# One norm scale on GpSimd for two row tiles (four in the first layer) in a four-layer graph network

### Which function is being tuned?

```python
h = jnp.maximum(_layernorm(x, axis=-1), 0.0)
x = x + _L0_gnn_ref(h, adj, ...)   # layer 1: edge weights adj * exp(leaky_relu), two hops
h = jnp.maximum(_layernorm(x, axis=-1), 0.0)
x = x + _L1_gnn_ref(h, adj, ...)   # layer 2: exp(tanh) weights times adj, A @ x @ w
h = jnp.maximum(_layernorm(x, axis=-1), 0.0)
x = x + _L2_gnn_ref(h, adj, adj, ...)   # layer 3: attention, 8 heads, mask 2 * adj
h = jnp.maximum(_layernorm(x, axis=-1), 0.0)
x = x + _L3_gnn_ref(h, adj, L3_gnn_W)   # layer 4: mean over neighbours, concat, matmul
return x

def _layernorm(x, axis=-1, eps=1e-05):
    m = jnp.mean(x, axis=axis, keepdims=True)
    v = jnp.var(x, axis=axis, keepdims=True)
    return (x - m) / jnp.sqrt(v + eps)
```

### What does the change do?

The part rstd no longer stands once for each tile: rstd0 makes the scales of all four tiles in one pair of GpSimd instructions, and rstd1, rstd2 and rstd3 make those of two tiles each. Each waits for the statistics of its last tile. In the list the first rstd of each pair, with the norm and turn_h parts that need it where they stood too early, stands further back.

```diff
 ORDER (cut: the stretches around the norm of layer 4, of layer 3 and of layer 1)
-    stats3:1:2 turn:31:2 p_copy:31:2 t_exp:0:1 y_low:3:1 weight:3:2 var3:0:2 rstd3:0:2 t_exp:1:1 alpha1:0:1
-    t_pre:2:1 t_tanh:3:1 norm3:0:2 t_exp:2:1 t_pre:3:1 var3:1:2 stats0:0:0 var0:0:0 alpha1:1:1 stats0:1:0
-    a_high1:0:1 alpha1:2:1 a_low1:0:1 t_exp:3:1 ctx:3:2 a_high1:1:1 out2:1:2 alpha1:3:1 turn_h3:0:2 a_high1:2:1
-    a_low1:1:1 a_low1:2:1 rstd0:0:0 a_high1:3:1 a_low1:3:1 rstd3:1:2 x_out2:1:2 stats3:2:2 var3:2:2 agg1:0:1
-    stats3:3:2 rstd3:2:2 norm3:1:2 var3:3:2 inv2:0:1 scale2:0:1 agg1:1:1 var0:1:0 rstd3:3:2 turn_h3:1:2
-    norm3:2:2 x2:0:1 norm3:3:2 stats0:2:0 turn_h3:2:2 turn_h3:3:2 stats2:0:1 agg1:2:1 inv2:1:1 high3:0:2
+    stats3:1:2 turn:31:2 p_copy:31:2 t_exp:0:1 y_low:3:1 weight:3:2 var3:0:2 t_exp:1:1 alpha1:0:1 t_pre:2:1
+    t_tanh:3:1 t_exp:2:1 t_pre:3:1 var3:1:2 stats0:0:0 var0:0:0 alpha1:1:1 stats0:1:0 a_high1:0:1 alpha1:2:1
+    a_low1:0:1 t_exp:3:1 ctx:3:2 a_high1:1:1 out2:1:2 alpha1:3:1 a_high1:2:1 a_low1:1:1 a_low1:2:1 a_high1:3:1
+    a_low1:3:1 rstd3:0:2 norm3:0:2 turn_h3:0:2 x_out2:1:2 stats3:2:2 var3:2:2 agg1:0:1 stats3:3:2 norm3:1:2
+    var3:3:2 inv2:0:1 scale2:0:1 agg1:1:1 var0:1:0 rstd3:1:2 turn_h3:1:2 norm3:2:2 x2:0:1 norm3:3:2 stats0:2:0
+    turn_h3:2:2 turn_h3:3:2 stats2:0:1 agg1:2:1 inv2:1:1 high3:0:2 var0:2:0 high3:1:2 scale2:1:1 low3:0:2
...
-    scale2:2:1 z:1:2 rstd2:0:1 rstd0:1:0 x2:2:1 var2:1:1 rstd2:1:1 stats2:2:1 inv2:3:1 norm2:0:1 scale2:3:1
-    var2:2:1 x2:3:1 stats2:3:1 rstd2:2:1 var2:3:1 z:2:2 z_copy:0:2 z:3:2 z_copy:1:2 norm2:1:1 turn_h2:0:1
-    turn_h2:1:1 rstd2:3:1 norm2:2:1 stats0:3:0 z_copy:2:2 z_copy:3:2 turn_h2:2:1 norm2:3:1 turn_h2:3:1 adj3:0:2
-    var0:3:0 norm0:0:0 adj3:1:2 norm0:1:0 adj3:2:2 mix3:0:2 adj3:3:2 turn_adj:0:0 high2:0:1 low2:0:1 high2:1:1
-    rstd0:2:0 low2:1:1 x3:0:2 adj_copy:0:0 rstd0:3:0 qk:0:1 norm0:2:0 qk:1:1 turn_h0:0:0 norm0:3:0 turn_h0:1:0
+    low3:1:2 x2:1:1 var2:0:1 stats2:1:1 inv2:2:1 agg1:3:1 z:0:2 scale2:2:1 z:1:2 x2:2:1 var2:1:1 rstd2:0:1
+    stats2:2:1 inv2:3:1 norm2:0:1 scale2:3:1 var2:2:1 x2:3:1 stats2:3:1 var2:3:1 z:2:2 z_copy:0:2 z:3:2
+    z_copy:1:2 norm2:1:1 turn_h2:0:1 turn_h2:1:1 rstd2:1:1 norm2:2:1 stats0:3:0 z_copy:2:2 z_copy:3:2
+    turn_h2:2:1 norm2:3:1 turn_h2:3:1 adj3:0:2 var0:3:0 adj3:1:2 adj3:2:2 mix3:0:2 adj3:3:2 turn_adj:0:0
+    high2:0:1 low2:0:1 high2:1:1 low2:1:1 x3:0:2 adj_copy:0:0 rstd0:0:0 norm0:0:0 norm0:1:0 qk:0:1 norm0:2:0
...
+def rstd_tiles(layer, i):
+
+    return slice(0, NT) if layer == 0 else slice(2 * i, 2 * i + 2)
...
-        minus_half = sb("minus_half", [P, 1])
+        minus_half = sb("minus_half", [P, NT])
...
                     layer = int(name[-1])
-                    pool.wait_ge(done[f"var{layer}"], at(f"var{layer}", i, g))
-                    pool.tensor_scalar(var_eps[:, layer, i:i + 1], mean_var[layer][:, i, 1:2], LN_EPS, 0.0, ALU.add, ALU.add)\
-                        .then_inc(s_eps, 1)
+                    mine = rstd_tiles(layer, i)
+                    pool.wait_ge(done[f"var{layer}"], at(f"var{layer}", mine.stop - 1, g))
+                    pool.tensor_scalar(var_eps[:, layer, mine], mean_var[layer][:, mine, 1:2].rearrange("p t o -> p (t o)"),
+                                       LN_EPS, 0.0, ALU.add, ALU.add).then_inc(s_eps, 1)
                     eps += 1
                     pool.wait_ge(s_eps, eps)
-                    pool.tensor_tensor(rstd[layer][:, i:i + 1], var_eps[:, layer, i:i + 1], minus_half[:, :], ALU.pow)\
+                    pool.tensor_tensor(rstd[layer][:, mine], var_eps[:, layer, mine], minus_half[:, mine], ALU.pow)\
                         .then_inc(done[name], 1)
...
-                    dve.wait_ge(done[f"rstd{layer}"], at(f"rstd{layer}", i, g))
+                    dve.wait_ge(done[f"rstd{layer}"], at(f"rstd{layer}", 0 if layer == 0 else i // 2, g))
```

More of the change, by code:

```diff
@@ L45 @@
-    stats3:3:2 rstd3:2:2 norm3:1:2 var3:3:2 inv2:0:1 scale2:0:1 agg1:1:1 var0:1:0 rstd3:3:2 turn_h3:1:2
-    norm3:2:2 x2:0:1 norm3:3:2 stats0:2:0 turn_h3:2:2 turn_h3:3:2 stats2:0:1 agg1:2:1 inv2:1:1 high3:0:2
-    var0:2:0 high3:1:2 scale2:1:1 low3:0:2 low3:1:2 x2:1:1 var2:0:1 stats2:1:1 inv2:2:1 agg1:3:1 z:0:2
-    scale2:2:1 z:1:2 rstd2:0:1 rstd0:1:0 x2:2:1 var2:1:1 rstd2:1:1 stats2:2:1 inv2:3:1 norm2:0:1 scale2:3:1
-    var2:2:1 x2:3:1 stats2:3:1 rstd2:2:1 var2:3:1 z:2:2 z_copy:0:2 z:3:2 z_copy:1:2 norm2:1:1 turn_h2:0:1
@@ L50 @@
-    turn_h2:1:1 rstd2:3:1 norm2:2:1 stats0:3:0 z_copy:2:2 z_copy:3:2 turn_h2:2:1 norm2:3:1 turn_h2:3:1 adj3:0:2
-    var0:3:0 norm0:0:0 adj3:1:2 norm0:1:0 adj3:2:2 mix3:0:2 adj3:3:2 turn_adj:0:0 high2:0:1 low2:0:1 high2:1:1
-    rstd0:2:0 low2:1:1 x3:0:2 adj_copy:0:0 rstd0:3:0 qk:0:1 norm0:2:0 qk:1:1 turn_h0:0:0 norm0:3:0 turn_h0:1:0
-    turn_h0:2:0 mix3:1:2 turn_h0:3:0 q_out:0:1 mix3:2:2 k_out:0:1 deg:0:0 x_bias:0:1 turn_adj:1:0 x3:1:2
-    high0:0:0 x3:2:2 mix3:3:2 high0:1:0 adj_copy:1:0 x3:3:2 q_low:0:1 turn_adj:2:0 adj_copy:2:0 k_low:0:1
@@ L55 @@
[L55 to L79, removed]
@@ L80 @@
-    turn:18:1 x1:2:0 turn:19:1 p_copy:17:1 negate:23:1 mask:24:1 inverse:22:1 hop2:3:0 p_copy:18:1 p_copy:19:1
[L81 to L88, removed]
+    stats3:1:2 turn:31:2 p_copy:31:2 t_exp:0:1 y_low:3:1 weight:3:2 var3:0:2 t_exp:1:1 alpha1:0:1 t_pre:2:1
@@ new lines @@
+    qk:1:1 turn_h0:0:0 norm0:3:0 turn_h0:1:0 turn_h0:2:0 mix3:1:2 turn_h0:3:0 q_out:0:1 mix3:2:2 k_out:0:1
+    deg:0:0 x_bias:0:1 turn_adj:1:0 x3:1:2 high0:0:0 x3:2:2 mix3:3:2 high0:1:0 adj_copy:1:0 x3:3:2 q_low:0:1
+    turn_adj:2:0 adj_copy:2:0 k_low:0:1 low0:0:0 low0:1:0 score:0:1 turn_adj:3:0 mask:0:1 negate:0:1 g_c:0:0
+    exp:0:1 mask:1:1 negate:1:1 mask:2:1 mask:3:1 exp:1:1 g_c:1:0 inverse:0:1 adj_copy:3:0 g_bias:0:0 g_bias:1:0
+    negate:2:1 g_c:2:0 score:1:1 negate:3:1 mask:4:1 scale:0:1 inverse:1:1 exp:2:1 qk:2:1 g_c:3:0 turn:0:1
@@ new lines @@
+    g_bias:2:0 exp:3:1 mask:5:1 mask:6:1 scale:1:1 g_ab:0:0 turn:1:1 g_bias:3:0 negate:4:1 negate:5:1 q_out:1:1
+    negate:6:1 inverse:2:1 exp:4:1 exp:5:1 p_copy:0:1 scale:2:1 mask:7:1 si:0:0 exp:6:1 inverse:3:1 g_ab:1:0
+    q_low:1:1 x_bias:1:1 g_copy:0:0 si_copy:0:0 inverse:4:1 p_copy:1:1 score:2:1 inverse:5:1 e_pre:0:0 e_pre:1:0
+    g_copy:1:0 e_exp:0:0 g_low:0:0 scale:3:1 mask:8:1 inverse:6:1 scale:4:1 g_low:1:0 alpha0:0:0 e_pre:2:0
+    mask:9:1 e_exp:1:0 turn:2:1 g_ab:2:0 qk:3:1 negate:7:1 turn:3:1 mask:10:1 turn:4:1 g_ab:3:0 scale:5:1 v:0:1
@@ new lines @@
+    e_exp:2:0 a_high0:0:0 alpha0:1:0 a_low0:0:0 e_pre:3:0 mask:11:1 k_out:1:1 p_copy:2:1 negate:8:1 g_copy:2:0
+    p_copy:3:1 alpha0:2:0 e_exp:3:0 a_high0:1:0 k_low:1:1 g_low:2:0 a_high0:2:0 alpha0:3:0 a_low0:1:0 negate:9:1
+    g_copy:3:0 p_copy:4:1 a_low0:2:0 negate:10:1 a_high0:3:0 scale:6:1 v_out:0:1 g_low:3:0 exp:7:1 a_low0:3:0
+    inverse:7:1 turn:5:1 negate:11:1 p_copy:5:1 v:1:1 score:3:1 mask:12:1 scale:7:1 exp:8:1 turn:6:1 deg:1:0
+    hop1:0:0 hop1:1:0 v_out:1:1 sum1:0:0 exp:9:1 sum1:1:0 hop1:2:0 turn:7:1 inv1:0:0 inverse:8:1 scale:8:1
@@ new lines @@
+    mask:13:1 mix1:0:0 mask:14:1 inv1:1:0 inverse:9:1 sum1:2:0 exp:10:1 x_bias:2:1 exp:11:1 negate:12:1
+    inverse:10:1 u_high:0:0 negate:13:1 scale:9:1 p_copy:6:1 mix1:1:0 mask:15:1 inv1:2:0 negate:14:1 turn:8:1
+    hop1:3:0 inverse:11:1 negate:15:1 dinv:0:1 mix1:2:0 u_low:0:0 exp:12:1 sum1:3:0 scale:10:1 inv1:3:0
+    p_copy:7:1 p_copy:8:1 exp:13:1 u_high:1:0 score:4:1 turn:9:1 u_high:2:0 inverse:12:1 exp:14:1 mask:16:1
+    mix1:3:0 scale:11:1 inverse:13:1 turn:10:1 u_high:3:0 weight:0:1 turn:11:1 u_low:1:0 x_bias:3:1 u_low:2:0
@@ new lines @@
+    mask:17:1 exp:15:1 p_copy:9:1 u_low:3:0 mask:18:1 negate:16:1 ctx:0:1 inverse:14:1 exp:16:1 p_copy:10:1
+    negate:17:1 mask:19:1 inverse:15:1 scale:12:1 hop2:0:0 p_copy:11:1 deg:2:0 exp:17:1 inverse:16:1 negate:18:1
+    scale:13:1 mix2:0:0 scale:14:1 scale:15:1 negate:19:1 turn:12:1 x1:0:0 scale:16:1 p_copy:12:1 score:5:1
+    exp:18:1 turn:13:1 hop2:1:0 inverse:17:1 mask:20:1 mask:21:1 inverse:18:1 exp:19:1 stats1:0:0 negate:20:1
+    mix2:1:0 var1:0:0 negate:21:1 turn:14:1 turn:15:1 scale:17:1 mask:22:1 inverse:19:1 mask:23:1 x1:1:0
@@ new lines @@
+    scale:18:1 exp:20:1 inverse:20:1 p_copy:13:1 turn:16:1 hop2:2:0 scale:19:1 turn:17:1 p_copy:14:1 stats1:1:0
+    score:6:1 negate:22:1 mix2:2:0 exp:21:1 inverse:21:1 scale:20:1 var1:1:0 p_copy:15:1 exp:22:1 p_copy:16:1
+    turn:18:1 x1:2:0 turn:19:1 p_copy:17:1 negate:23:1 mask:24:1 inverse:22:1 hop2:3:0 p_copy:18:1 p_copy:19:1
+    scale:21:1 stats1:2:0 mask:25:1 rstd1:0:0 mask:26:1 mix2:3:0 negate:24:1 exp:23:1 var1:2:0 turn:20:1
+    inverse:23:1 mask:27:1 x1:3:0 negate:25:1 scale:22:1 stats1:3:0 var1:3:0 turn:21:1 exp:24:1 scale:23:1
@@ new lines @@
+    negate:26:1 norm1:0:0 inverse:24:1 turn:22:1 p_copy:20:1 weight:1:1 turn:23:1 norm1:1:0 rstd1:1:0 norm1:2:0
+    exp:25:1 p_copy:21:1 exp:26:1 p_copy:22:1 ctx:1:1 negate:27:1 turn_h1:0:0 norm1:3:0 p_copy:23:1 turn_h1:1:0
```

(10 more changed lines are left out.)

### What does the profiler show before the change?

The page is one execution under the profiler, slowest core; times in us unless marked ns, Lnnn a source line. Parts: engine busy times, 40 slices in busy tenths (PEclk is TensorE's granted clock), DMA queues, the critical chain, the costliest instruction groups (busy, mean ns, idle before and its releaser), DMA issues.

```text
span 1622.5 us, 34761 instructions
## 1 busy us (share of the span) xinstructions
PE 1497.5 (92%) x11932; PEld 1248.7 (77%) x11932; DVE 1225.3 (76%) x3961; ACT 1184.1 (73%) x2771; POOL 732.5 (45%) x1607
## 2 busy tenths in 40 slices
PE   6698998989989898998989989898998989989887
PEld 5577887878878687887878878787887878878765
DVE  6677787877778677786877778687786877778663
ACT  4379495986949679495976949679494976949673
POOL 0146363453635436363453636435363453636352
PEclk9799999999999999999999999999999999999999
DMA  5001001010100101001010100101001010100000
GB/s 175 1 1 40 1 2 53 1 53 1 34 20 2 53 1 53 1 2 53 2 54 1 40 14 2 53 1 53 1 2 53 1 54 1 40 27 2 1 14 14
DMA packets 29885, 39.71 MB, mean 24 GB/s; under 512 B 1936, under 2 KB 21008, under 8 KB 29712
## 3 DMA queue, kind: packets, MB, share of 16 engines
q1 hardware_dynamic: 29712, 37.49, 7.4%
HBM read 29.10 MB, written 8.39 MB: 23 GB/s over the span
## 4 chain that ended last, share of the span: by engine, by line
PE 71%; DVE 8%; DMA 7%; ACT 7%; issue 2%; POOL 2%; SPq 0%; POOLq 0%; DVEq 0%; ACTq 0%
PE bank L402 22%; PE bank L527 11%; PE bank L520 7%; PE bank L422 7%; PE bank L434 5%; PE bank L441 5%; PE bank L440 5%; DMA out_dram<-x 5%; PE bank L538 4%; PE bank L461 3%; DMA x<-in_x_dram 3%; PE bank L481 2%; ACT probs_t L696 2%; ACT scores L684 2%; DVE alpha_low L843 2%
## 5 line engine op out<-in xcount | busy, mean ns | idle before, releaser
L755 POOL TENSOR_SCALAR scores<-scores,inverse 128x512 f32<-128x512 f32 x512 | 368.4, 724 | 166.2 <-DVE inverse L923 165.6
L684 ACT ACTIVATE scores<-scores,minus_peak 128x512 f32<-128x512 f32 x512 | 376.4, 746 | 22.6 <-POOL minus_peak L750 20.8
L918 DVE CUSTOM_DVE_ANT_0 scores<-bank,adj 128x512 f32<-128x512 f32 x512 | 339.4, 682 | 66.4 <-PE bank L520 63.4
L527 PE MATMUL bank<-ident,scores 128*128 128x128 f32 x2048 | 292.7, 277 | 16.0 <-DVE value_low L853 11.2
L696 ACT COPY probs_t<-bank 128x512 f32<-128x512 f32 x512 | 293.4, 598 | 7.4 <-PE bank L527 7.4
L527 PEld LDWEIGHTS bank<-ident,scores 128*128 128x128 f32 x2048 | 226.7, 140 | 85.6 <-issue 48.0
L750 POOL TENSOR_SCALAR minus_peak<-peak 128x1 f32<-128x1 f32 x512 | 114.9, 227 | 365.8 <-DVE peak L918 358.8
L736 POOL TENSOR_SCALAR var_eps<-mean_var 128x1 f32<-128x1 f32 x256 | 67.6, 264 | 315.1 <-DVE mean_var L798 310.2
L402 PE MATMUL bank<-wg,ht 128*128 128x258 f32 (+1 forms) x768 | 160.1, 352 | 3.6 <-DVE wg L967 3.6
L740 POOL TENSOR_TENSOR rstd<-var_eps,minus_half 128x1 f32<-128x1 f32 x256 | 151.3, 591 | 21.3
L600 ACT ACTIVATE ht<-bank 128x512 fp32r<-128x512 f32 x128 | 69.5, 595 | 119.1 <-PE bank L461 119.0
(11 more groups left out here) (124 smaller groups left out, 3274.3 us busy)
## 6 DMA issues: line engine op xcount, KB each, us to landing
adj<-in_adj_dram SPq DMA_DIRECT2D x16, 1024.0 KB, 6.0
x<-in_x_dram SPq DMA_DIRECT2D x16, 512.0 KB, 4.0
out_dram<-x SPq DMA_DIRECT2D x16, 512.0 KB, 6.9
probs_t<-in_L_gnn_Wk_dram SPq DMA_DIRECT2D x1, 768.0 KB, 5.9
probs_t<-in_L_gnn_Wv_dram SPq DMA_DIRECT2D x2, 256.0 KB, 7.0
probs_t<-in_L_gnn_W_dram SPq DMA_DIRECT2D x1, 512.0 KB, 7.7
probs_t<-in_L_gnn_bk_dram SPq DMA_DIRECT2D x1, 384.0 KB, 7.5
probs_t<-in_L_gnn_aw_dram SPq DMA_DIRECT2D x1, 256.0 KB, 6.3
```

The source lines that it names most:

```text
L527: last = pe.transpose(to[:, c * P:(c + 1) * P], scores[:, i % RING, c * P:(c + 1) * P], ident[:, :])
L684: act.activation(scores[:, s, :], scores[:, s, :], ACT.Exp, bias=minus_peak[:, s:s + 1], accum_out=sums[:, s:s + 1]).then_inc(done["exp"], 1)
L755: pool.tensor_scalar(scores[:, s, :], scores[:, s, :], inverse[:, s:s + 1], 0.0, ALU.mult, ALU.add)\
L918: dve.tensor_tensor_reduce(scores[:, s, :], bank[b][:, :], adj[par][:, r, :], MASK_SCALE, LOWEST, ALU.mult, ALU.max, peak[:, s:s + 1]).the ...
```

### What were the times without the change?

| what | value |
|---|---|
| median of 3 runs | 1623.25 us (1622.59 to 1623.36) |
| profiled execution, its own time | 1624.32 us |
| its span in the trace | 1622.5 us |
| PE busy | 1497.5 us (92%) |
| DVE busy | 1225.3 us (76%) |
| ACT busy | 1184.1 us (73%) |
| POOL busy | 732.5 us (45%) |
| chain that ended last | PE 71%, DVE 8%, DMA 7%, ACT 7%, issue 2%, POOL 2% |
| wait of ACT for POOL's minus_peak, whole span | 20.8 us in 31 waits |
| PE busy, granted clock, 645 to 650 us | 2.65 of 5.00 us, 0.84 |
| PE busy, granted clock, 650 to 652 us | 2.00 of 2.00 us, 0.56 |
| PE busy, granted clock, 652 to 656 us | 3.57 of 4.00 us, 1.00 |
| PE busy, granted clock, 656 to 664 us | 8.00 of 8.00 us, 1.00 |

### What happened to the run time?

The kernel now needs 2.2% more time.

The changed kernel takes 1659.88 us in the median of 4 runs (1654.99 to 1660.53), the kernel before 1623.3 us beside it: a ratio of 1.0218 (95% interval 1.0198 to 1.0239), 36.6 us more. The profiled execution took 1660.53 us, its span is 1658.7 us.

The account below looks back on a forecast made before the run. PE was taken to bound the kernel (92% busy); 1.0 us net for each of 15 seams gave +15 us, with nothing counted for attention: 1638 us, range 1625 to 1652.

Parts of the forecast that it names:

- The step on where the time is lost: Between two graphs: PE stands some 1.8 us for layer 4's first norm tile; the delay stays, as PE then has no gap.
- The term of the seam: Between two graphs' attention: PE's stand less what comes back, 1.0 us net in each of 15 seams, +15 us.
- a shorter wait for this tile: Last norm tile of layer 4: PE's wait of 0.43 us for it shrinks, giving part of the stand back.
- The wait for tile 3's statistics: Layer 4's norm: the scale of tiles 2 and 3 now waits for tile 3's statistics; no size given.
- the slow clock: PE behind its stand in the seam: the clock may be low again (0.56 before); with it the seam loses 1.6 us.
- the full-clock case: The seam without a low clock behind PE's stand: a loss nearer 0.7 us.
- The step on attention: Attention stages: less GpSimd work shortens waits for it; about as likely as not one us or two come back.

### Why the direction was right and the size was not

The forecast was 1638 us, 15 us more than before, within 1625 to 1652; measured were 1659.88 us, 36.6 us more. It was made of one term, 1.0 us net for each of 15 seams between two attention stages, and of nothing for attention.

**The main cause.** The pair makes the first norm tile of layer 4 wait for the statistics of a second one, and its part was put behind the last alpha_low. TensorE's transposes of that tile stand in TensorE's order ahead of the aggregation of layer 2, which has operands ready by then, and hold it back. With layer 4's norm put back whole (single scales in their old places) the changed kernel took 1635.97 us, 13.4 us over the kernel before: some 23 of the 36.6 us belong to this one norm. Changing only the place of its first tile in the kernel before, with all scales single, took 1644.35 us, 21 us more. Putting only this place back in the changed kernel gave 1652.7 us, 7 us less than the change, as the pair of the last two tiles then holds TensorE.

**The step on where the time is lost held.** The forecast said that TensorE would stand behind alpha_low for the first norm tile, and that the delay would stay, as TensorE has no gap behind it. In one seam traced after the change it stood 2.76 us for it, where before the transposes followed at once. They began 0.47 us behind the end of alpha_low in place of 1.39 us ahead of it, 1.86 us later, and the forecast had 1.8. Layer 3's transposes stood 5.48 us behind layer 4's first product in the mean, before and after.

**The term of the seam was mis-sized: 1.0 us was taken, 1.53 measured.** It has two parts. At the full clock the forecast had 0.7 us, and it is 0.96 in the mean. The scale of tiles 2 and 3 waits for the statistics of tile 3, so the transposes of the last tile begin 4.65 us behind alpha_low in place of 3.70, and layer 4's first product follows them by 3.1 us, before and after. The forecast counted on a shorter wait for this tile; the wait did shrink, from 0.43 to 0.28 us, but the tile itself came later. The wait for tile 3's statistics it had named and given no duration: with only the place of the first tile put back, 0.63 us were left at the full clock, and with only that place changed in the kernel before it was 0.4 us.

The other part is the slow clock. It was taken as 0.9 us beyond the full-clock case, 0.3 us in the mean of the seams. In six of 13 seams it came, and the seam there was 0.9 to 2.0 us longer than at the full clock, 0.57 us in the mean of all 13; in the seam with the 2.76 us the low clock (0.50) held through 24 products of the aggregation, over 5.56 us. With 12 products put ahead of the wait, TensorE stood 0.63 us in that seam, the clock stayed at 1.00 behind it, the long seams went back to 7.8 us but for one, and the kernel was 6.5 us faster than the change, with more work. The Trainium skill, in "TensorE: Matmul & The Clock Gate", part 1, says that "the default state is throttled, and activity releases the throttle"; the trace agrees, 0.50 behind the stand and 1.00 where it was filled.

**The step on attention had the wrong sign.** It said that there as likely as not 1 or 2 us in all would come back, since ScalarE waits 20.8 us in all for GpSimd. That wait did fall, to 16.8 us, and nothing followed: counted from layer 4's first product with adj_t, the products of layer 1's aggregations, which reach to 57 us, stand at the same places before and after, within 0.01 us in the mean of ten graphs. Then layer 2's norm takes 0.47 us a graph, for which the sum had nothing. With the pairs of this norm alone the kernel before went from 1623.2 to 1631.7 us, ratio 1.0046 (1.0031 to 1.0061). With single scales VectorE normed tiles 1 and 2 while GpSimd made the scale of tile 3; with pairs tiles 2 and 3 both stand behind the last scale, and TensorE waits for the last of them. Here are its transposes with the pairs of this norm alone:

```profile
730.07 0.44 PE L466 MATMUL bank<-ident,h 128*128 128x128 f32 x2 [0.27 <-DVE h L817]
```

The scale itself came no later: counted as above, it was ready at 60.7 us with single scales and with the pair. But the last norm instruction took 0.79 us in place of 0.41, beside a running scale of attention on GpSimd. By these rows this longer instruction is an estimated 0.3 to 0.4 of the 0.47 us (TensorE's wait of 0.27 us as the least, the 0.38 us added to the instruction as the most). No run separates it from the order of the two tiles.

**Left out of the sum: layer 3's norm, 0.20 us a graph.** Its last two tiles wait in the same way, as VectorE's timeline of the changed kernel shows:

```profile
680.49 0.41 DVE L816 TENSOR_SCALAR h<-x,mean_var,rstd 128x256 f32<-128x256 f32 x1 [0.91 <-POOL rstd L745]
...
681.16 0.40 DVE L816 TENSOR_SCALAR h<-x,mean_var,rstd 128x256 f32<-128x256 f32 x1
```

TensorE is at these transposes from 680.83 on and starts those of the last tile at 681.61, behind its norm. This term was read from the traces: from these transposes to the next product it was 0.87 us in every kernel with layer 3's scales single, and 1.03 to 1.10 in those with pairs. No run changed this norm alone.

**The sum of the parts.** The seams' stretch behind alpha_low is 21.6 us (1.53 us in 13 seams, 1.15 in the first and 0.68 in the last), layer 2's norm 0.47 us in 15 graphs, 7.1, layer 3's 0.20 us in 15 seams, 3.0, and the load of the next graph's x, which ended 0.19 us later in the mean of 13 seams, 2.5: 34.2 of the 36.2 us between the two traced spans. The other 2 us lie ahead of the first seam and behind the last. With the seams alone the time would be some 1645 us; the two norms that the sum had at nothing carry it to some 1655. Why the load ended later is open: it varied by 1.4 to 2.4 us from seam to seam in every trace, and with the 12 products added to the changed kernel it was only 0.08 us later than before.

### What carries over to other kernels?

An operation that is made once for two tiles waits for the later one and releases both at once, so it takes from the consumer what hid it: count the wait of the first tile and the work left behind the last, and set them against the work saved only where the engine that does it ends a wait. Before a part is moved in a list that fixes each engine's order, look at what stands behind its consumer on the bottleneck engine, as all of that moves with it. Where TensorE stands idle longer than before, what follows may run at half the clock, as it did in six of 13 seams here: price both cases from rows of the same trace.

### What did the runs show of the hardware?

The last norm tile of layer 2 took 794 ns in the changed kernel, against 394 to 413 ns for the other tiles of that norm and for all four before. DVE's instructions that write h, in the stretch of one such norm (duration ns min/median/max, first and last start), before and after:

```profile
L811 DVE TENSOR_SCALAR h<-x,mean_var,rstd x4: 396/404/413, 723.9 to 725.5; 128x256 f32<-128x256 f32 x4
```

```profile
L816 DVE TENSOR_SCALAR h<-x,mean_var,rstd x4: 394/406/794, 741.5 to 743.2; 128x256 f32<-128x256 f32 x4
```

The long one starts at 743.2, while GpSimd runs an attention scale of 128x512 that began just before it:

```profile
743.06 0.76 POOL L760 TENSOR_SCALAR scores<-scores,inverse 128x512 f32<-128x512 f32 x1
```

After the change this came in 15 of 16 graphs, each time with a start 0.11 to 0.12 us into such a scale. In the kernel before 15 norm tiles started at least 0.5 us into one and took 0.40 us, and during 15 others one began, and they took 0.41. With the pairs of layer 2's norm alone the longest was 791 ns. The Trainium skill, in "GPSIMD Engine Reference", section 8, says that GpSimd shares its SBUF interfaces with VectorE, with contention for VectorE instructions of some kinds; the doubled norm beside a running scale agrees with that, but the overlap was not taken away in a run, so it is not shown to be the cause. An instruction over two or four columns in place of one was not free on GpSimd either: the power instruction took 0.71 us over two and 1.03 us over four columns in one seam, against 0.56 us over one in most of the seam before.
